# The gated recurrence started on the first input piece, with work moved between engines and stages around it, in a two-layer vision tower on one core

**Profiler page.** One profiled execution on the slowest core, in us unless ns is written; L12 is line 12 of the kernel. 1 busy time (PEld: TensorE's weight loads), 2 busy tenths in 40 slices (PEclk: granted clock), 3 DMA queues, 4 the chain that ended last, 5 costly groups with the idle time before them and its releaser, 6 DMA issues. The chain is left out here.

```text
span 656.3 us, 24934 instructions
## 1 busy us (share of the span) xinstructions
PE 557.9 (85%) x10766; PEld 490.6 (75%) x10766; DVE 487.6 (74%) x1411; ACT 399.6 (61%) x693; POOL 40.3 (6%) x51
## 2 busy tenths in 40 slices
PE   2786858459999999999999896889999998765996
PEld 2564524349999999999999675879888878753586
DVE  2455978678989888888887996576667765975466
ACT  3263775368888888888888412566777761751531
POOL 0000000130100000000001000121011010041000
PEclk9999859569999999999999996799999997985999
DMA  9900500301111111111111300100000000002000
GB/s 230 307 1 35 148 17 2 97 4 50 38 45 46 46 47 46 46 46 46 46 46 39 107 2 6 58 3 2 4 3 4 2 3 1 1 0 74 0 17 23
DMA packets 37150, 28.58 MB, mean 44 GB/s; under 512 B 3727, under 2 KB 34112, under 8 KB 37088
## 3 DMA queue, kind: packets, MB, share of 16 engines
q1 hardware_dynamic: 33366, 25.61, 13.2%
q10 hardware_dynamic: 3722, 2.10, 1.3%
HBM read 16.01 MB, written 1.96 MB: 27 GB/s over the span
## 5 line engine op out<-in xcount | busy, mean ns | idle before, releaser
L1205 PE MATMUL moe_ps<-moe_xm,expert_halves 128*128 128x74 f16 x3072 | 120.4, 200 | 8.0 <-DVE moe_xm L1362 7.9
L1205 PEld LDWEIGHTS moe_ps<-moe_xm,expert_halves 128*128 128x128 f16 x3072 | 113.5, 99 | 9.1 <-DVE moe_xm L1362 7.1
L1292 ACT ACTIVATE moe_gates<-moe_ps,expert_scale 128x1184 f32<-128x1184 f32 x64 | 79.8, 1247 | 17.4 <-PE moe_ps L1219 16.5
L1213 PE MATMUL moe_ps<-moe_state,expert_halves 128*128 128x74 f16 x1984 | 76.9, 196 | 0.0
L1004 ACT COPY moe_ps<-expert_bias 128x1184 f32<-128x1184 f32 x64 | 73.4, 1148 | 2.1
L1213 PEld LDWEIGHTS moe_ps<-moe_state,expert_halves 128*128 128x128 f16 x1984 | 70.9, 97 | 0.0
L1371 DVE SCALAR_TENSOR_TENSOR moe_terms<-moe_gates 128x592 f32<-128x592 f32 x64 | 49.5, 774 | 6.8 <-ACT moe_gates L1292 2.1
L1219 PE MATMUL moe_ps<-moe_state,expert_halves 128*128 128x74 f16 x992 | 43.7, 196 | 0.0
L1380 DVE SCALAR_TENSOR_TENSOR moe_hf<-moe_gates 128x296 f32<-128x296 f32 x64 | 29.9, 467 | 16.7 <-ACT moe_gates L1300 16.7
L1680 PEld LDWEIGHTS thr_ps<-thr_h_hi,expert_halves 128*128 128x128 f16 x864 | 27.9, 96 | 15.3 <-DVE thr_h_hi L1947 15.3
L1680 PE MATMUL thr_ps<-thr_h_hi,expert_halves 128*128 128x32 f16 x864 | 32.9, 177 | 6.2 <-DVE thr_h_hi L1947 6.2
(11 more groups left out here) (388 smaller groups left out, 1295.3 us busy)
## 6 DMA issues: line engine op xcount, KB each, us to landing
hs<-moe_state SPq DMA_DIRECT2D x32, 148.0 KB, 2.2
moe_later<-moe_state SPq DMA_DIRECT2D x32, 148.0 KB, 2.2
front_region<-in_x_dram SPq DMA_DIRECT2D x6, 576.0 KB, 11.1
gates_f<-in_L_ffn_Wi_dram SPq DMA_DIRECT2D x1, 2048.0 KB, 19.4
gates_f<-in_L_ffn_Wh_dram SPq DMA_DIRECT2D x1, 2048.0 KB, 21.3
rel_pos_scores<-front_second SPq DMA_DIRECT2D x2, 528.0 KB, 3.6
front_second<-rel_pos_scores SPq DMA_DIRECT2D x8, 128.0 KB, 2.6
ffn_w<-in_L_ffn_w_dram ACTq DMA_DIRECT2D x2, 512.0 KB
```

Of the source, the lines that this page charges most:

```text
L1205: last = nc.tensor.matmul(dst, wgt[0][:, ex, q, :], rhs[k], start=False, stop=False, skip_group_check=True)
L1213: nc.tensor.matmul(dst, wgt[1][:, ex, q, :], state[:, 1 - s, 0, ex, :], start=False, stop=False, skip_group_check=True)
L1292: nc.scalar.activation(gates[:, g, :, 0:G, :].rearrange("p e q n -> p e (q n)"), ps[:, g * EG:(g + 1) * EG, 0:G * N], ACT.Tanh, scale=scal ...
```

**Old kernel.**

| what | value |
|---|---|
| time, median of 3 runs | 660.25 us (659.95 to 661.02) |
| profiled execution | 658.05 us, span 656.3 us |
| mean granted TensorE clock | 0.924 |
| busy PE / PEld | 557.9 us (85%) / 490.6 us (75%) |
| busy DVE / ACT / POOL | 487.6 us (74%) / 399.6 us (61%) / 40.3 us (6%) |
| span of the steps of the LSTM, us from the start | about 139 to 355 |
| thread layer, recurrence | 407.6 to 543.5 us |
| thread layer, mixing | 544.0 to 592.1 us |

**Computes.**

```python
# x: (32, 3, 96, 96) images -> 36 patches + 1 class token = 37 tokens of width 128 for each of 32 images
h = tokens(x)                                   # patch projection and norm
h = h + L0_attn(layernorm(h))                   # 8 heads, relative positions
h = h + L0_ffn(layernorm(h))                    # 8 LSTM experts, top 2 of 8 by router, 32 steps
h = h + L1_attn(layernorm(h))
h = h + L1_ffn(layernorm(h))                    # 8 experts + 1 shared, top 2

def L1_attn(x, ...):                            # 4 threads k, batch b = 32, 37 positions t
    x = x + positions
    xp = einsum('kij,btj->kbti', wih, x) + bih
    def step(h, xt):                            # 37 steps in order
        gh = einsum('kij,kbj->kbi', whh, h) + bhh
        xr, xz, xn = split(xt, 3); hr, hz, hn = split(gh, 3)
        r, z = sigmoid(xr + hr), sigmoid(xz + hz)
        n = tanh(xn + r * hn)
        h = (1 - z) * n + z * h
        return h, h
    gru_out = scan(step, 0, xp)
    q, k, v = (einsum('kij,btj->kbti', w, x) for w in (wq, wk, wv))
    attn_out = softmax(q k^T / sqrt(128) + window_mask) v      # windows of 5 to 8 positions
    beat = einsum('kij,kbtj->kbti', w_beat, concat(gru_out, attn_out))
    thr = layer_norm(beat + x, norm_g, norm_b)  # for each thread
    out = einsum('ij,btj->bti', w_mix, concat_threads(thr))
    return layer_norm(out + x, bn_g, bn_b)
```

**Change tried.**

- Front: ScalarE makes the high halves `high(0)`, `high(1)` of the LSTM's input weights before the second root instead of around it; VectorE makes the high halves of the recurrent weights before `measure(1)`, and two of the four low halves (and one part of another) that stood behind the keys are made before them. `cells(2)` moves into `normalise(0)`.
- LSTM stage: `x_lo` moves from GpSimd to VectorE, ahead of the router's logits. The rows of the second and third range are added behind all the mask products instead of between them. The zeroing of the bias rows moves from GpSimd to ScalarE.
- Thread layer: the recurrence needs the first piece alone; turning and splitting of the other pieces, and the turns of the beat and mix weights, move into steps 0 to 4 and the last three steps. The attention starts one step later. The two sums over all rows on GpSimd (`x1`, `x1s`) go: positions are added on VectorE in six parts with `bn_b` inside steps 10 to 25, and the shift row enters the mix product as a fifth matmul. ScalarE loads the table of the square root at the end of the recurrence.
- Mixing block: what GpSimd did with the first two groups is done by VectorE, without the addition of `bn_b`; the scaling of the mix weights by the norm's gain and the product for the shift row move here. One clearing of the semaphores ahead of the last stage goes.

```diff
@@ -477,20 +477,20 @@
...
             root2(0)
+            high(0)
+            high(1)
             act.wait_ge(S["cols"], 64)
...
             positions(1)
-            high(0)
             root2(1)
-            high(1)
+            high(2)
             turned(1)
...
             queries(2)
-            high(2)
             positions(2)
...
@@ -793,6 +793,9 @@
...
                 c.chain(S["h"], ins)
+                if g == 0:
+                    cells(2)
+                    nc.vector.memset(bdp[:, :, 0:HEADS], 0.0).then_inc(S["bd_zero"], 1)
                 v.wait_ge(S["std"], g + 1)
...
@@ -869,8 +872,6 @@
...
             normalise(0)
-            cells(2)
-            nc.vector.memset(bdp[:, :, 0:HEADS], 0.0).then_inc(S["bd_zero"], 1)
             renormalise(0)
...
@@ -878,18 +879,20 @@
...
             nc.vector.tensor_scalar(scale[:, 3:4], sbits[:, 0:1].bitcast(F32), 2.0 ** -13, None, ALU.mult).then_inc(S["scale"], 1)
+            v.wait_ge(S["scale"], 4)
+            for k, (g0, g1, col) in enumerate(PARTS):
+                nc.vector.tensor_scalar(ew.hi[1][:, :, g0:g1, :], raw[:, 1, :, g0:g1, :], scale[:, col + 1:col + 2], None, ALU.mult).then_inc(S["whi_v"], 1)
             measure(1)
...
             renormalise(1)
-            v.wait_ge(S["scale"], 4)
             nc.vector.tensor_scalar(brow[:], brow[:], scale[0:32, 0:1], gate_half[:], ALU.mult, ALU.mult).then_inc(S["brow"], 1)
-            for k, (g0, g1, col) in enumerate(PARTS):
-                nc.vector.tensor_scalar(ew.hi[1][:, :, g0:g1, :], raw[:, 1, :, g0:g1, :], scale[:, col + 1:col + 2], None, ALU.mult).then_inc(S["whi_v"], 1)
             queries(0)
             lower(1, 0)
+            lower(1, 1)
+            lower(0, 1)
             queries(1)
             queries(2)
-            lower(1, 1)
+            lower(1, 2)
             keys(1)
...
@@ -915,7 +918,7 @@
...
-            for n, k in ((1, 2), (0, 0), (0, 1), (0, 2)):
+            for n, k in ((0, 2), (0, 0)):
                 lower(n, k)
...
@@ -1067,8 +1070,7 @@
...
                     nc.gpsimd.tensor_copy(iota16[:], iota[:]).then_inc(S["iota16"], 1)
-                    pool.wait_ge(S["x_hi"], 1)
-                    nc.gpsimd.tensor_tensor(x_lo[:].rearrange("p (b s) -> p b s", s=TOK), by_image, x_hi[:].rearrange("p (b s) -> p b s", s=TOK), ALU.subtract).then_inc(S["x_lo"], 1)
+                    pool.wait_ge(S["xt"], 3)
                     pool.wait_ge(S["bo"], 32)
...
@@ -1111,6 +1113,8 @@
...
                         nc.vector.tensor_copy(xt[:, at:at + wd], ps[:, n, 0:wd]).then_inc(S["xt"], 1)
+                    v.wait_ge(S["x_hi"], 1)
+                    nc.vector.tensor_tensor(x_lo[:].rearrange("p (b s) -> p b s", s=TOK), by_image, x_hi[:].rearrange("p (b s) -> p b s", s=TOK), ALU.subtract).then_inc(S["x_lo"], 1)
                     v.wait_ge(S["lg"], 1)
...
@@ -1350,7 +1356,6 @@
...
                     nc.gpsimd.memset(tw.ones, 1.0).then_inc(S["gru_pool"], 1)
-                    nc.gpsimd.memset(tw.brow, 0.0).then_inc(S["gru_pool"], 1)
...
                                 recurrent_low(n)
+                        if m == 2:
+                            nc.scalar.activation(tw.zeros, ident[:].unsqueeze(1).to_broadcast([P, 8, P]), ACT.Copy, scale=0.0).then_inc(S["gru_zero"], 1)
                     nc.scalar.activation(bits[:, 0:1].bitcast(F32), scale[:, 3:4], ACT.Sqrt).then_inc(S["table"], 1)
...
@@ -1464,9 +1469,10 @@
...
                             recurrent_biases()
-                        if m > KINDS and m % KINDS == 1:
-                            rows(m // KINDS - 1)
-                    rows(len(RANGES) - 1)
+                        if m == KINDS + 1:
+                            rows(0)
+                    for r in range(1, len(RANGES)):
+                        rows(r)
...
     CHUNK = 4
-    LATER = {0: 1, 1: 2, 3: 3, 4: 4, 7: 5, 10: 6, 13: 7, 16: 8, 19: 9}
+    LATER = {2: 1, 3: 2, 6: 3, 9: 4, 12: 5, 15: 6, 18: 7, 21: 8, 24: 9}
...
@@ -1637,14 +1644,12 @@
...
                     nc.gpsimd.memset(h_zero[:], 0.0).then_inc(S["pool"], 1)
+                    nc.gpsimd.memset(first[:], 0.0).then_inc(S["pool"], 1)
+                    nc.gpsimd.memset(shift_row[:], 0.0).then_inc(S["pool"], 1)
                     nc.gpsimd.memset(xw[:, NTOK:WCOLS], 0.0).then_inc(S["xw_pad"], 1)
+                    pool.wait_ge(S["pool"], 2)
+                    nc.gpsimd.memset(first[0:1, :], 1.0).then_inc(S["pool"], 1)
                     nc.gpsimd.tensor_copy(ident16[:], ident[0:TW, 0:TW]).then_inc(S["mask"], 1)
-                    pool.wait_ge(S["bn"], 48)
-                    pool.wait_ge(S["x_lo"], 3)
-                    nc.gpsimd.tensor_tensor(x1[:], x1[:], pos[:], ALU.add).then_inc(S["x1s"], 1)
-                    pool.wait_ge(S["x1s"], 1)
-                    pool.wait_ge(S["shift_sb"], 1)
-                    nc.gpsimd.tensor_tensor(x1s[:], x1[:], shift_row[:].unsqueeze(1).to_broadcast([P, TILES, D]), ALU.add).then_inc(S["x1s"], 1)
...
                     def later_input(n):
...
                             inputs_there(chunk_steps(LATER[n])[-1])
-                            pe.wait_ge(S["xn_sb"], 1 + sum(i < n for i in LATER))
-                            if n >= 3:
-                                pe.wait_ge(S["v_sb"], (n - 2) // 3 + 1)
+                            if n <= 3:
+                                pe.wait_ge(S["xn_sb"], LATER[n])
                             else:
-                                pe.wait_ge(S["xt"], 2)
-                            new_input(V_BANK, LATER[n])
+                                pe.wait_ge(S["pt_sb"], n // 3 - 1)
+                            new_input(T_BANK, LATER[n])
...
@@ -1782,21 +1782,17 @@
...
                     inputs_turned(0)
-                    weights_turned(1, WB)
-                    weights_turned(3, WB + 4)
-                    weights_turned(2, WM)
-                    inputs_turned(1)
                     inputs_there(1)
...
                     new_bias().then_inc(s_n, 1)
-                    pe.wait_ge(S["wt"], 6)
                     inputs(1, 0).then_inc(s_z, 1)
...
                     new_input(T_BANK, 0)
+                    inputs_turned(1)
                     inputs_turned(2)
...
@@ -1807,27 +1803,31 @@
...
                             new_bias()
-                        c = n // 3
-                        if n % 3 == 0:
-                            if n == 0:
-                                pe.wait_ge(S["xt"], 3)
+                        c, phase = (n - 1) // 3, (n - 1) % 3
+                        if n >= 1 and phase == 0:
+                            if n == 1:
                                 pe.wait_ge(S["mask"], 2)
-                                pe.wait_ge(S["xn_sb"], 1)
-                            if 2 <= c <= WINDOWS:
+                            if 2 <= c:
                                 attended(c - 2)
...
                                 queries(c)
-                        elif n % 3 == 1:
+                            else:
+                                pe.wait_ge(S["e"], WINDOWS)
+                                weights_turned(S_BANK, WB)
+                        elif n >= 1 and phase == 1:
                             if c < WINDOWS:
                                 scores(c)
+                            else:
+                                pe.wait_ge(S["v_sb"], WINDOWS)
+                                weights_turned(V_BANK, WB + 4)
                             if 1 <= c:
                                 turned(c - 1)
-                        else:
+                        elif n >= 1:
                             if c < WINDOWS:
                                 values(c)
-                            if n == 2:
-                                shifts()
-                            if c == WINDOWS:
+                            else:
+                                pe.wait_ge(S["wt"], 3)
+                                weights_turned(S_BANK, WM)
                                 attended(c - 1)
...
@@ -1877,15 +1877,17 @@
...
-                    high(0)
-                    for n, bank in enumerate((1, 3)):
+                    def beat_weights(n, bank):
                         act.wait_ge(S["wtp"], 2 + n)
...
                                                  ACT.Copy, scale=(0.5, 1.0)[x]).then_inc(S["wt"], 1)
-                    act.wait_ge(S["wtp"], 4)
-                    nc.scalar.copy(wt[:, WM:WM + K, :].rearrange("p k j -> p (k j)"), ps[:, 2, :]).then_inc(S["wt"], 1)
-                    high(1)
+
+                    def mix_weights():
+                        act.wait_ge(S["wtp"], 4)
+                        nc.scalar.copy(wt[:, WM:WM + K, :].rearrange("p k j -> p (k j)"), ps[:, S_BANK, :]).then_inc(S["wt"], 1)
+
+                    high(0)
                     act.wait_ge(S["win"], 16)
...
@@ -1900,30 +1902,38 @@
...
                         nc.scalar.activation(tn[:], npre[:], ACT.Tanh, scale=scale[:, 3:4]).then_inc(s_tn, 1)
```

(130 more changed lines are left out.)

**After the run.** Run time went down by 2.9%.

| what | before | after |
|---|---|---|
| time, median | 660.1 us (658.13 to 661.02, 4 runs) | 642.5 us (639.87 to 642.78, 4 runs) |
| ratio after / before | | 0.971 (0.968 to 0.974) |
| profiled execution / span | 658.05 / 656.3 us | 642.78 / 640.9 us |
| mean granted TensorE clock | 0.924 | 0.933 |

The account below looks back on a forecast made before the run. It took chains of waits between engines, with no engine full, as the bound; 2.6 + 2.5 + 2.3 + 2.6 + 4.5 - 1.5 - 2.3 + 1.5 = 12.2 us, from 660.25 to 648.0 us, range 643.0 to 654.5.

Parts of the forecast that it names:

- the LSTM stage's term: LSTM stage: two gains, 2.5 us from the subtraction moved off GpSimd and 2.3 us from mask products ahead of row sums.
- The low half off GpSimd: LSTM stage: a 20-column cast lasts 3.10 us beside GpSimd's subtraction; on VectorE that falls mostly into a wait, 2.5 us gained.
- The mask products first: End of LSTM stage: TensorE stands 2.53 us for mask products behind row sums; turning the order gains 2.3 us.
- The start of the thread layer: Thread layer before its first step: 12 turns of weights, 2.65 us, leave the path; counted as 2.6 us gained.
- The first steps: First four step intervals: 5.4 us excess from the other pieces' turns and GpSimd's two sums, of which 4.5 us gained.
- The steps behind them: Later recurrence steps: six row sums in VectorE's gaps and one more loaded step, 1.5 us lost.
- The end of the recurrence: Behind the last step: trailing attention output and mix weights, and a no longer hidden 1.28 us table load, 2.3 us lost.
- The mixing block: Mixing block: loses GpSimd's slow tail, gets the weight scaling; with the dropped clearing, 1.5 us gained.
- The front: Front: two of four low halves, and the high halves, go into earlier gaps; exponential's table load limits next; 2.6 us gained.
- The rival: VectorE's added sums delay each step, a longer pause keeps TensorE's clock low through mixing: 663 us; slower given 0.04.

**Why the kernel became faster, and by more than was predicted.**

**The main cause.** The change takes away waits at the seams of three stages. The largest share that does not hang on the clock is the LSTM stage's. With that stage's two moves alone put back (the low half of its input on GpSimd, row sums between the mask products) the kernel took 649.8 us instead of 642.5: 7.3 of the 17.6 us, 6.7 by the segments of its trace. With the old thread layer alone it took 648.2 us, 5.7 more; with the old front alone 645.6 us, 3.1 more. These three are 16.1 us, each uncertain by some 3 us, so that the order of the first two is not settled by the times. The remaining 1.5 are assigned to nothing; they lie within the spread of the runs, and the two traces show changes of this size where the code is the same (the last stage alone is 0.9 us longer after).

**The step that failed: the LSTM stage's term.** Both of its terms were taken from a wait or a held operation that was not on the path that ends last. The prediction gave 2.5 us to the low half and 2.3 to the order, 4.8 together; it is 3.1 and 3.5 in the two traces, 6.7 with the stage put back, and 7.3 by the medians. By single terms the steps behind the first five were missed by more, 1.5 us lost against 0.9 gained, but the start and the first steps were overpriced by 2.5 together, and within the thread layer these cancel.
- *The low half off GpSimd.* The prediction saw that a cast of 20 columns lasted 3.10 us beside GpSimd's subtraction of 3.03 (it lasts 0.18 after), and took the 2.5 us from that. The path was wrong. With the subtraction back on GpSimd the cast lasted 0.18 us too, yet the stretch from the norm to the first masked inputs was 22.92 us, against 22.62 before and 19.57 in the changed kernel. What ended last was GpSimd's queue: the subtraction stood ahead of six operations that split an output bias, and the transfers behind them release the stage's barrier. The first masked inputs start 3.5 us behind the start of these transfers in all eight traces. GpSimd is done with the split 16.1 us behind the norm instead of 19.1, and this is the whole 3.05 us gained. VectorE's chain was the second one: ScalarE's last copy behind it ended 1.67 us ahead of the first masked inputs before, and in one kernel it ended 0.40 ahead, so by an estimate some 1.3 us would have come with the cast still held. That 2.5 was near 3.1 was luck.
- *The mask products first.* The prediction priced the wait of TensorE alone, 2.53 us. But VectorE's chain got rid of four row sums of 0.97 us each with the wait of 0.92 before them, and the last mask products begin 5.0 us sooner, counted from the stage's first mask product (30.6 us, not 35.6). The row sums then trail, so that the stretch behind is 10.8 us where it was 9.3. Net 3.5. The chain here was VectorE's and not TensorE's, and its row sums were what had to be priced.

**The start of the thread layer was over-estimated: 2.6 predicted, 0.9 measured** (0.5 against the kernel with the old thread layer alone). The twelve turns of weights (2.65 us) are gone, as predicted. But they had covered the wait for the first high half: TensorE now stands 1.42 us, and the input products begin 5.14 us behind the norm where they began at 6.44, so 1.3 us sooner. The rest went with the clock: the input products run at a granted clock of 0.50 for 3.47 us, where they took 1.98 us at 1.00. With six unused turns put into that wait the clock was 1.00 and the layer came to step 0 in 8.15 us, not 9.48. But with the table load left out and no turns put in, it was 1.00 as well and the layer took 8.05. So the lower clock cost 1.4 us here; that the missing turns brought it about is not shown.

**The first steps: 4.5 predicted, 3.7 measured.** Steps 0 to 5 fell from 22.38 us to 18.72; of the 18.6 us for the first four intervals that the prediction went by, 3.0 went. With the old thread layer they took 22.36 again.

**The steps behind them: 1.5 us lost were predicted, 0.9 gained came.** The six row sums put into VectorE's gaps cost nothing that shows: a step with a sum takes 3.33 to 3.48 us, steps of the same kind without one 3.33 and 3.47. The estimate also missed that the input pieces moved into steps with more room. Before, a step with scores and a piece took 3.83 us and one without 3.06; in the new place, beside the values, 3.37 against 3.06 to 3.13. With the pieces moved back to the scores' steps, and one more of them behind step 5, steps 5 to 36 took 3.4 us more.

**The end of the recurrence: 2.3 lost predicted, 1.5 to 1.8 measured.** Half of the mechanism held. The prediction named trailing attention output and mix weights and the table load. From step 36 to the first addition of mixing it is 7.25 us, 5.77 before and 5.47 with the old layer. The table load of 1.28 us, which ended at 531.06, is in that chain: TensorE's beat products start at 531.76. With the load left out the stretch took 4.13 us and the kernel 637.5 us. Of the difference 1.7 us are the load, 1.4 the clock that TensorE then got. TensorE's first beat product comes 3.75 us behind step 36, 1.99 before the change and 2.07 without the load: the load is nearly the whole loss, and the trailing work costs 0.1 us. The 1.4 us of the clock were no loss against the kernel before, whose first beat products ran at 0.50 too. The Trainium skill, "ScalarE: Activation LUTs", section "What ACT_TABLE_LOAD costs", gives about 1283 ns for the load and about 1380 ns more for a drain at each switch of sets; the first agrees with the 1.28 us here, the second is not seen as time behind the load, since the square root follows it by 0.02 us.

**The mixing block: 1.5 gained predicted, 0.9 to 1.0 measured at a like clock.** With GpSimd's six operations gone the tail is 3.13 us instead of 5.60, and the way from the last addition to the last stage's row statistics, where the clearing was dropped, is 0.9 shorter; most of that is given back in the middle of the block. From the block's first addition to the last stage's row statistics the two traces show 45.65 us before and 41.95 after. But two kernels with the same new block took 44.66 and 44.79, with the lower clock in the stretches where the kernel before had it. VectorE's product with the norm's gain had been stretched from 0.42 us to 1.50 beside GpSimd. The prediction called GpSimd's tail slow and did not price that its operations slow VectorE's too. The same effect held the cast in the LSTM stage.

**The front: 2.6 predicted, 1.7 in the two traces, 3.1 by the run, 3.7 by the means of all traces.** The runs do not tell these apart. The mechanism is seen: two of the four low halves are gone behind the keys (3.54 us instead of 5.93), and the first score maximum comes 2.44 us sooner (87.47 instead of 89.91). The exponential behind it gains only 1.75, as it now starts at 89.07, right behind its table load of 1.28 us from 87.78 on. That is the next limit that the prediction named.

**The rival did not come about.** It had VectorE's added sums delay each step and a low clock hold through the mixing block, for 663 us. The sums cost nothing that shows. The clock part exists but is smaller: 1.4 us before the first addition of mixing, and up to 2.8 us inside the block in two kernels with the same code there.

Summed by stage, the forecast was 2.6 for the front, 4.8 for the LSTM stage and 4.8 for the thread layer, against 3.1, 7.3 and 5.7 by the runs. The stages that gain were named; the LSTM stage was priced clearly too low, by a path that was not the last to end. The excess of the front lies within the spread of the runs, and that of the thread layer is partly clock: in the trace of the kernel with the old layer, too, the middle of the mixing block ran at the lower level.

**What to carry to other kernels.**

Price a reordering by the engine whose chain ends last in that stretch, with all that moves out of it, and not by the wait that another engine shows there. Where GpSimd and VectorE run side by side on SBUF, look through the whole trace for VectorE operations that last several times what their columns ask: each is a candidate for taking the GpSimd operation away, but what it is worth depends on which queue ends last there: in the LSTM stage it was GpSimd's own, with transfers behind it. Work taken off an engine ahead of a wait gives only what the wait leaves: here 1.3 of 2.65 us. Compare two traces of a stretch only with the granted clock of both beside them, and with other kernels that have the same code there. Place a table load by hand only where something else is still the last to end.

**What the runs showed of the hardware.**

- GpSimd's subtraction of 1184 columns held the VectorE operation that started beside it for all its length: 3.10 us beside 3.03, 3.01 beside 3.02, first a cast and then a subtraction of 10 columns (0.18 us each when free). Not every pair does this: in the changed kernel the same cast took 0.18 us beside a GpSimd cast of 0.42 us that started 0.01 us behind it. The Trainium skill, "SBUF — State Buffer", section "SBUF: two separate sides", says that the two share one pair of ports under an exclusive lock, which a GpSimd operation or certain kinds of VectorE operation hold for the whole instruction; the rows of 3.10 and 3.01 us agree. A held operation was not on the path that ended last in the LSTM stage, and was on it in the mixing block's tail, where 5.60 us became 3.13.
- The same pause of 2.3 us on TensorE was followed by a granted clock of 0.50 in the changed kernel and of 1.00 with the pieces in the scores' steps, and the difference is 1.4 us. Ahead of step 0 the same code ran at 0.50 in four kernels and at 1.00 in one, for 1.4 us; in the mixing block it took 41.95 us at a mean clock of 0.98 in four kernels, and 44.66 and 44.79 at 0.92 in two. The same goes for the front: in one stretch of 8 us (92 to 100) the clock was 0.64 in the changed kernel and 0.94 in that other one, with the same code there. Kernels whose code agrees there came to the front's end 2.8 us apart; that the clock makes up most of this spread is likely, and was not tried by itself.
- A DMA issue on ScalarE can hold back the work behind it:

```profile
578.25 2.05 ACTq L2279 DMA_DIRECT2D ffn_w<-in_L_ffn_w_dram  x1
...
581.11 0.21 ACT L213 ACTIVATE ffn_ln_std<-ffn_ln_var 128x10 f32<-128x10 f32 x1 [5.78 <-DVE ffn_ln_var L206]
```

  The same issue took 0.51 us in the kernel with the pieces in the scores' steps and in that with the unused turns. Where it took 2.05 us, the row statistics to the reciprocal of the last stage's norm took 4.22 us, against 3.45 and 3.39 in those two. Why it lasted so long stays open.
